# Graph attention, last layer: the order of one graph's work on three engines, a direct product for the last graph, and the order of the first product

**Profiler page.** The page is one execution under the profiler, slowest core; times in us unless marked ns, Lnnn a source line. Parts: engine busy times, 40 slices in busy tenths (PEclk is TensorE's granted clock), DMA queues, the critical chain, the costliest instruction groups (busy, mean ns, idle before and its releaser), DMA issues.

```text
span 364.3 us, 6624 instructions; the slowest of 8 cores (362.1 to 364.3 us)
## 1 busy us (share of the span) xinstructions
PE 354.2 (97%) x2264; PEld 311.4 (85%) x2264; DVE 301.9 (83%) x987; ACT 163.5 (45%) x365; POOL 146.2 (40%) x226
## 2 busy tenths in 40 slices
PE   6999999999999999999999999999999999999993
PEld 5998898898898898899789789789789789878882
DVE  4789899899978868899868699799599996549994
ACT  2533444244333243235356531434522647868990
POOL 3100780683480572690591000000000129636885
PEclk9999999999999999999999999999999999999997
DMA  7999940100200300210010004200000000001011
GB/s 184 313 273 270 135 114 3 65 0 2 66 2 13 118 1 7 72 52 2 2 55 12 0 1 130 67 2 0 2 0 0 3 0 2 1 4 43 24 45 65
DMA packets 9616, 19.55 MB, mean 54 GB/s; under 512 B 1648, under 2 KB 6640, under 8 KB 9456
## 3 DMA queue, kind: packets, MB, share of 16 engines
q1 hardware_dynamic: 9584, 19.14, 18.9%
HBM read 17.57 MB, written 1.57 MB: 53 GB/s over the span
## 4 chain that ended last, share of the span: by engine, by line
PE 93%; DVE 4%; DMA 1%; issue 1%; ACT 1%; SPq 0%; DVEq 0%
PE bank L118 22%; PE bank L120 21%; PE bank L119 21%; PE bank L363 5%; PE bank L433 4%; PE bank L434 4%; PE bank L555 3%; PE bank L636 3%; PE bank L402 2%; PE bank L622 2%; PE bank L653 2%; DMA features<-in_x 1%; DVE mixed L1127 1%; DVE h L1197 1%; PE bank L661 1%; PE bank L424 1%
## 5 line engine op out<-in xcount | busy, mean ns | idle before, releaser
L118 PE MATMUL bank<-weights_high,hT 128*128 128x384 f32 x288 | 101.4, 352 | 0.0
L120 PE MATMUL bank<-weights_high,hT 128*128 128x384 f32 x288 | 97.1, 337 | 0.0
L119 PE MATMUL bank<-weights_low,hT 128*128 128x384 f32 x288 | 96.7, 336 | 0.0
L118 PEld LDWEIGHTS bank<-weights_high,hT 128*128 128x128 f32 x288 | 54.3, 189 | 1.7 <-issue 0.8
L119 PEld LDWEIGHTS bank<-weights_low,hT 128*128 128x128 f32 x288 | 54.4, 189 | 0.9
L120 PEld LDWEIGHTS bank<-weights_high,hT 128*128 128x128 f32 x288 | 54.2, 188 | 0.0
L957 DVE TENSOR_TENSOR proj<-bank,directed_bias 128x384 f32<-128x384 f32 x72 | 38.9, 551 | 9.6 <-PE bank L120 9.3
L118 PE MATMUL bank<-hT,weights_high 128*128 128x512 f32 x108 | 44.2, 409 | 0.0
L120 PE MATMUL bank<-hT,weights_low 128*128 128x512 f32 x108 | 42.2, 390 | 0.0
L119 PE MATMUL bank<-hT,weights_high 128*128 128x512 f32 x108 | 42.1, 390 | 0.0
L732 ACT ACTIVATE h<-h,shift,rstd 128x384 f32<-128x384 f32 x24 | 17.0, 707 | 46.7 <-POOL shift L1377 46.7
(11 more groups left out here) (130 smaller groups left out, 754.0 us busy)
## 6 DMA issues: line engine op xcount, KB each, us to landing
raw_weights<-in_weights SPq DMA_DIRECT2D x17, 576.0 KB, 4.8
out<-features SPq DMA_DIRECT2D x8, 192.0 KB, 1.9
directed_bias<-in_directed_bias SPq DMA_DIRECT2D x1, 1152.0 KB, 15.8
features<-in_x SPq DMA_DIRECT2D x4, 192.0 KB, 4.0
features<-in_x SPq DMA_DIRECT2D x1, 768.0 KB, 11.0
raw_weights<-in_weights SPq DMA_DIRECT2D x3, 192.0 KB, 5.8
directed_bias<-in_directed_bias SPq DMA_DIRECT2D x3, 192.0 KB, 7.2
directed_gamma<-in_directed_gamma SPq DMA_DIRECT2D x1, 576.0 KB, 9.3
```

The costliest lines, as they stand in the source:

```text
L118: pe.matmul(out, left[0], right[0], start=start, stop=False)
L119: pe.matmul(out, left[0], right[1], start=False, stop=False)
L120: return pe.matmul(out, left[1], right[0], start=False, stop=stop)
```

**Old kernel.**

- median of 3 runs: 370.5 us (367.67 to 370.53)
- profiled execution, its own time: 366.04 us
- span of the slowest core (core 3): 364.3 us
- TensorE busy: 354.2 us, 97%
- VectorE busy: 301.9 us, 83%
- ScalarE busy: 163.5 us, 45%
- GpSimd busy: 146.2 us, 40%

**Task.**

```python
def _L3_gnn_ref(input_graph, adj, Wq, bq, Wk, bk, Wv, bv, beta):
    q = _split_heads(input_graph @ Wq + bq)        # 12 heads of 32
    k = _split_heads(input_graph @ Wk + bk)
    v = _split_heads(input_graph @ Wv + bv)
    scores = jnp.einsum('bhqd,bhkd->bhqk', q, k) / jnp.sqrt(HD)
    adj_e = adj[:, None, :, :]
    scores = scores + beta * adj_e
    scores = jnp.where(adj_e > 0, scores, -9e15)
    probs = jax.nn.softmax(scores, axis=-1)
    out = jnp.einsum('bhqk,bhkd->bhqd', probs, v)
    return out.transpose(0, 2, 1, 3).reshape(...)
...
h = jnp.maximum(_layernorm(x, axis=-1), 0.0)
x = x + _L3_gnn_ref(h, adj, ...)
```

**Patch.** In the attention layer TensorE now makes the outputs of the graph before ahead of the scores of the next graph, does the back transposes between the two sets of transposes, and has the fills behind the second set (two of them between the sets in the first two graphs). VectorE takes the outputs first, then the scores of one tile, the transposed probabilities, the other scores, and it finishes a graph before the second probabilities; the sums are found at the end of a graph's turn. One query-key fill goes to the other ring of banks.

The last graph is computed another way: the transposed probabilities are the stationary operand and the values, with a column of ones behind each head, the moving one. So the product comes out with nodes in the partitions and the sum of each head beside its output, in two banks of its own, half by half. It needs no copy, no back transposes and no sums by GpSimd. VectorE takes the reciprocals, scales and adds for each half.

At the start, the first product runs over all chunks with the high part of the weights first and the low parts after; some small VectorE work is reordered.

```diff
@@ -63,14 +64,13 @@
 
 FIRST_FILLS = [(0, what) for what in ("T0", "T1", "T2", "T3", "M0", "M1", "M2", "M3", "M4", "M5")]
 FILLS_BEFORE = [(n, f"{what}{g}") for g in range(GROUP) for n, what in ((0, "V"), (1, "T"))]
-FILLS_AHEAD = {2: [(1, "M2")]}
-FILLS_AFTER = {0: [(1, "M0")], 1: [(1, "M1")], 2: [(1, "M3")], 3: [(1, "M4")], 4: [(1, "M5")],
-               6: [(1, "V0")], 8: [(1, "V1")], 10: [(1, "V2")], 12: [(1, "V3")]}
+FILLS_BETWEEN = {0: [(1, "M0")], 1: [(1, "M2")]}
+FILLS_BEHIND = {0: [(1, "M1")], 1: [(1, "M3"), (1, "M4")], 2: [(1, "M5")], 3: [(1, "V0")], 4: [(1, "V1")], 5: [(1, "V2")], 6: [(1, "V3")]}
 RINGS = [FIRST_FILLS[bank::2] for bank in range(2)]
 RINGS += [[(0, "V1"), (0, "V3")], [(0, "V2")]]
 CONTEXT_BANKS = (2, 3)
-RINGS[0] += [(0, "V0"), (1, "T1"), (1, "T3"), (1, "M0"), (1, "M2"), (1, "M3"), (1, "M4"), (1, "M5"), (1, "V0"), (1, "V1"), (1, "V2"), (1, "V3")]
-RINGS[1] += [(1, "T0"), (1, "T2"), (1, "M1")] + [(n, f"O{g}") for n in range(HALVES) for g in range(GROUP)]
+RINGS[0] += [(0, "V0"), (1, "T1"), (1, "T3"), (1, "M0"), (1, "M2"), (1, "M4"), (1, "M5"), (1, "V0"), (1, "V1"), (1, "V2"), (1, "V3")]
+RINGS[1] += [(1, "T0"), (1, "T2"), (1, "M1"), (0, "O0"), (1, "M3")] + [(n, f"O{g}") for n in range(HALVES) for g in range(GROUP)][1:-1]
 
 
 LAST_GRAPH = (HALVES - 1, GROUP - 1)
@@ -141,6 +141,7 @@
         mix_bank, value_bank, score_bank = banks[2:4], [banks[i] for i in (4, 7, 2, 4)], banks[5:7]
         head_bank, probsT_bank = [banks[2], banks[3], banks[4], banks[7]], banks[5:7]
         fill_bank = ring_bank + probsT_bank
+        last_bank = [head_bank[0], head_bank[2]]
 
 
         ident, upper_t, lower_t, upper = (sb(n, [P, NODES]) for n in ("ident", "upper_t", "lower_t", "upper"))
@@ -158,7 +159,7 @@
         b_gamma, b_beta = sb("bilinear_gamma", [P, BILINEAR, FEATS]), sb("bilinear_beta", [P, BILINEAR, FEATS])
         v_bias, qk_bias = sb("v_bias", [P, FEATS]), sb("qk_bias", [P, 2, CHUNKS])
         minus_q_bias, edge, minus_edge = sb("minus_q_bias", [P, CHUNKS]), sb("edge", [P, 1]), sb("minus_edge", [P, 1])
-        head_value = sb("head_value", [P, HALVES, GROUP, HEADS, HEAD])
+        head_value = sb("head_value", [P, HALVES, GROUP, HEADS, WIDE])
         pre_stats, pre_mv = sb("pre_stats", [P, GROUP, 6]), sb("pre_mv", [P, GROUP, 2])
         pre_var, pre_rstd, pre_shift = (sb(n, [P, GROUP]) for n in ("pre_var", "pre_rstd", "pre_shift"))
         stats, mv = sb("stats", [P, GROUP, 6]), sb("mv", [P, GROUP, 2])
@@ -369,11 +371,20 @@
 
 
 
-            def wait_first_chunk(c):
-                if c < CHUNKS - 1:
-                    pe.wait_ge(first_low_done[c], 1)
-                else:
-                    pe.wait_ge(split_done, 1)
+            def first_product():
+
+                into, w = w_bank[0][:, 0:FEATS], [part[:, 0, :, :] for part in w_of(0)]
+                for c in range(CHUNKS):
+                    pe.wait_ge(*((first_high_done, c + 1) if c < CHUNKS - 1 else (high_done, 1)))
+                    for part in (0, 1):
+                        pe.matmul(into, hT_of(0, c, 0)[part], w[0][:, c, :], start=(c == 0 and part == 0), stop=False)
+                    if c == 0:
+                        transpose_h(0, 2)
+                        high_score(0, 1)
+                for c in range(CHUNKS):
+                    pe.wait_ge(*((first_low_done[c], 1) if c < CHUNKS - 1 else (split_done, 1)))
+                    last = pe.matmul(into, hT_of(0, c, 0)[0], w[1][:, c, :], start=False, stop=(c == CHUNKS - 1))
+                last.then_inc(proj_in_psum, 1)
 
             def project(t, g, matrices=range(MATS)):
                 pe.wait_ge(hT_ready, nth(t, g))
@@ -385,10 +396,6 @@
                     if g == 0 and n:
                         wait_weights(t, m)
                     for c in range(CHUNKS):
-                        if n == 0:
-                            if c == 1:
-                                high_score(0, 1)
-                            wait_first_chunk(c)
                         last = product(pe, w_bank[n % MATS][:, 0:FEATS], hT_of(t, c, g), [part[:, m, c, :] for part in w_of(t)],
                                        start=(c == 0), stop=(c == CHUNKS - 1))
                     last.then_inc(proj_in_psum, 1)
@@ -443,8 +450,7 @@
                 transpose_h(0, 1)
                 keep_clock(1)
                 high_score(0, 0)
-                project(0, 0, matrices=(0,))
-                transpose_h(0, 2)
+                first_product()
                 project(0, 1, matrices=(0,))
                 transpose_h(0, 3)
                 project(0, 2, matrices=(0,))
@@ -650,9 +656,25 @@
                 into = ring_of(n, f"O{g}")
                 for c in range(ROWS):
                     for j in range(ROW_TILES):
-                        last = pe.matmul(into[j * HEAD:(j + 1) * HEAD, c * NODES:(c + 1) * NODES], head_value[:, n, g, c * ROW_TILES + j, :],
+                        last = pe.matmul(into[j * HEAD:(j + 1) * HEAD, c * NODES:(c + 1) * NODES], head_value[:, n, g, c * ROW_TILES + j, 0:HEAD],
                                          probsT[:, g % 2, j, c, :], start=True, stop=True)
                 last.then_inc(outT_in_psum, 1)
+
+            def last_outputs(s):
+
+                n, g = LAST_GRAPH
+                if s == 0:
+                    pe.wait_ge(head_value_ready, nth(n, g))
+                    pe.wait_ge(ones_ready, 1)
+                    pe.wait_ge(heads_ready, GRAPHS * ROW_TILES)
+                for part, copied in enumerate((pT_ready_act, pT_ready_dve)):
+                    pe.wait_ge(copied, (GRAPHS - 1) * SETS + s + 1)
+                    for c in range(ROWS):
+                        j = s * TILES + part
+                        k = c * ROW_TILES + j
+                        last = pe.matmul(last_bank[s][:, k * WIDE:(k + 1) * WIDE], probsT[:, g % 2, j, c, :],
+                                         head_value[:, n, g, k, :], start=True, stop=True)
+                last.then_inc(last_in_psum, 1)
 
             def transpose_outputs(graph_nth):
                 n, g = graph_nth // GROUP, graph_nth % GROUP
@@ -662,22 +684,23 @@
                 last.then_inc(out_in_psum, 1)
 
             def attention():
-                for v in range(UNITS):
-                    if v % SETS == 0 and v + SETS < UNITS:
-                        head_scores(v // SETS + 1)
-                    for item in FILLS_AHEAD.get(v, ()):
+                for graph_nth in range(GRAPHS):
+                    if graph_nth:
+                        outputs(graph_nth - 1)
+                    if graph_nth + 1 < GRAPHS:
+                        head_scores(graph_nth + 1)
+                    for i in range(ROWS * TILES):
+                        transpose_prob(graph_nth * SETS, i)
+                    for item in FILLS_BETWEEN.get(graph_nth, ()):
                         fill(*item)
+                    if graph_nth:
+                        transpose_outputs(graph_nth - 1)
                     for i in range(ROWS * TILES):
-                        transpose_prob(v, i)
-                    if v >= SETS:
-                        if v % SETS == 0:
-                            outputs(v // SETS - 1)
-                        else:
-                            transpose_outputs(v // SETS - 1)
-                    for item in FILLS_AFTER.get(v, ()):
+                        transpose_prob(graph_nth * SETS + 1, i)
+                    for item in FILLS_BEHIND.get(graph_nth, ()):
                         fill(*item)
-                outputs(GRAPHS - 1)
-                transpose_outputs(GRAPHS - 1)
+                for s in range(SETS):
+                    last_outputs(s)
 
 
             pe.wait_ge(built, 7)
@@ -857,14 +880,13 @@
                     if g == 0:
                         pre_norm(FIRST_A + 1, (2, 3))
                     head_exponent(g // TILES, (g % TILES,))
-                for v in range(UNITS):
-                    for item in FILLS_AHEAD.get(v, ()):
-                        take(*item)
-                    take_probsT(v)
-                    if v + SETS < UNITS:
-                        head_exponent(v + SETS)
-                    for item in FILLS_AFTER.get(v, ()):
-                        take(*item)
+                for graph_nth in range(GRAPHS):
+                    for v, fills in ((graph_nth * SETS, FILLS_BETWEEN), (graph_nth * SETS + 1, FILLS_BEHIND)):
+                        take_probsT(v)
+                        if v + SETS < UNITS:
+                            head_exponent(v + SETS)
+                        for item in fills.get(graph_nth, ()):
+                            take(*item)
 
             def take_first_high(c):
                 at = first_chunk(c)
@@ -1034,9 +1056,9 @@
                 take_projection(0, 3, matrices=(0,))
                 split_low(0, 2)
                 take_projection(0, 0, matrices=(1,))
-                pre_norm_stats(1, 0)
                 take_projection(0, 1, matrices=(1,))
                 add_scores(0)
```

(80 more changed lines are left out.)

**Predicted.** The prediction took TensorE to bound the kernel. It summed -2.4 (tail) - 0.3 (last transposes) - 0.2 (start) + 0.5 (new order) = -2.4 us, giving 368.0 us, with a range of 364.0 to 370.6 us.

**Outcome.** Run time went up by 0.52%.

The kernel became slower: 369.84 us median (367.76 to 370.92, 20 runs) against 367.69 us (365.63 to 370.53, 20 runs) of the kernel before, measured beside it. The ratio is 1.0052, with a 95% interval of 1.0037 to 1.0067. On another chip the same two kernels gave 368.3 (10 runs) and 365.81 us (19 runs), ratio 1.0068 [1.0044, 1.0092].

The account below looks back on a forecast made before the run.

Parts of the forecast that it names:

- What bounds the kernel: In late graphs of the last layer TensorE is busy all 5.25 us, so the new order can't gain there.
- The cost of the new order: Inside the attention layer, a late graph was put at 5.25 to 5.5 us, losing 0.2 to 1 us over four graphs.
- The last two sets of transposes: Near the kernel's end, the sixth graph's outputs no longer stand between these two sets: 0.3 us more saved.
- The tail: From the start of the last transposes to the kernel's end: about 6.3 us instead of 8.75, 2.4 us saved.
- The mis-sized term: The last graph's products, after the last probability copy, were put at 0.8 us.
- The start: At the kernel's start, high products first can close only gaps like the 0.28 us one, so 0.2 us saved.
- The strongest way to the other side: Outputs and scores wait for ScalarE and VectorE, 0.6 us in each of seven graphs, ending at 372 us; no chance given.

**Why the prediction was wrong.**

The main cause of the slowdown is the new order of the attention layer: put alone into the old kernel it took 369.5 us against 366.06, ratio 1.0083 [1.0055, 1.0112], and in the traces it lengthens the stretch from the first head scores to the last transposes from 52.84 to 56.70 us. Most of that is two waits of TensorE, 1.7 us ahead of the first outputs and 1.2 us ahead of the fifth graph's scores. With both taken away the changed kernel took 365.67 us, ratio 0.9993 [0.9970, 1.0015], and the stretch 53.67 us.

The forecast of 368.0 us lies near the measured 369.84 by luck. It took 2.4 us off the 370.5 us that three executions of the kernel before had given, and the 20 beside the changed kernel gave 367.69. From that time the same sum gives 365.3 us, 4.5 us too low.

- **What bounds the kernel: right.** TensorE was busy for all of a late graph, and moving its work could gain nothing there. It didn't.
- **The cost of the new order, 0.2 to 1 us (0.5 in the sum): this step failed.** It walked the queues through one late graph and multiplied by four. That part was about right: a late graph takes 5.38 us instead of 5.25, and there are three such rounds between the fifth graph's scores and the last one's, so 0.4 us. But the first graphs, whose fills are query and key products, weren't walked through. The first outputs share a ring of banks with the second query product. The change moved them up until they come directly behind it, and ScalarE reads that product only after six exponentials (1.86 us). With only the banks of the first two query products exchanged, the kernel took 366.69 us where the changed one beside it took 368.3. The fifth graph's scores need the last query-key product, which had also moved to directly ahead of its use. Both waits come once. The measured cost of the order alone was 56.70 - 52.84 = 3.9 us up to the last transposes, of which 8.30 - 7.46 = 0.8 us comes back behind them: 3.0 us net, not 0.5.
- **The last two sets of transposes, 0.3 us closer together: right.** They start 1.86 us apart instead of 2.30 on six cores, and 1.7 us on the two others. The outputs between them are gone, and so is a wait of 0.6 us ahead of these outputs. In their place stand the back transposes of the graph before (0.5 us) and a new wait of 0.52 us for ScalarE's copy of the set before, which stands behind the last exponentials and the last value product.
- **What stays of the longer stretch with both waits away**, 53.67 - 52.84 = 0.8 us, is an estimate of 0.4 us from the three late rounds, 0.5 us of back transposes that used to run behind the last transposes, and 0.5 us of the new wait less 0.6 us of the old one. No kernel changed these one by one.
- **The tail, 2.4 us saved: right in kind, too large.** On core 5 it went from 8.30 to 7.00 us, 1.3 us less. Between the slowest cores of the two profiles it went from 8.75 to 6.84 us, where 6.3 was forecast. The mis-sized term is the product: 0.8 us was put down, the trace shows 2.61 to 2.77. So it ends 3.5 us after the last transposes start, and not 2.3. More than half of that is made good behind it: the first half's reciprocal, scaling and addition run while the product of the second half is still being made. Each of the 24 passes loads 128 columns of probabilities where the old form loaded 32 of values: 2.61 us / 24 = 109 ns a pass against 0.86 / 24 = 36. The Trainium skill, "TensorE: Matmul & The Clock Gate", section "LDWEIGHTS (loading the stationary operand)", gives a load as columns / 1.2 ns: by that an estimate of 107 ns for 128 columns and 27 ns for 32. The spacing of the passes in this trace agrees for 128 columns, though the record of one such load is 192 ns long and overlaps the next; for 32 columns the measured spacing is 36 ns and decides. Part of the tail's gain isn't the direct product's either: with the order alone the tail was already 7.46 us, since the graph before is finished earlier. Put alone into the old kernel the direct product gave 1.0001 [0.9967, 1.0034] in the time of the slowest core, while the tail was 1.1 us shorter in its trace.
- **The start, 0.2 us saved: not refuted.** Alone it gave 0.9987 [0.9968, 1.0005].
- **The strongest way to the other side** was said to be a wait in each of seven graphs, 0.6 us each. Its direction and its engine (ScalarE) were right; the form was wrong. There were two single waits of 1.7 and 1.2 us and almost nothing per graph.

Measured again beside each other on another chip, the two kernels let the account be closed. The stretch up to the last transposes grew by 56.68 - 52.84 = 3.8 us and the tail shrank by 8.30 - 7.00 = 1.3 us on core 5, so 2.5 us are lost, and the times differed by 368.3 - 365.81 = 2.5 us.

A cause that looked good and isn't the main one: in the first profile of the changed kernel two cores had a granted clock of 0.81 from 20 to 34 us, and reached the attention layer 2 to 3 us late. On another chip the changed kernel was 0.68% slower with a clock of 1.00 there on all cores of its profile. The three parts measured alone, -0.13%, +0.01% and +0.83%, add up to +0.71% without a clock term, each with an interval of 0.2 to 0.3% to either side. That low clock was no single event on the first chip: in 19 of the 20 runs of the changed kernel one of cores 0 to 3 had a mean clock under 0.992, and these four cores took 367.1 us at the median where cores 4 to 7 took 365.1. The kernel before was slower on that chip as well, 367.69 us against 365.81 to 366.06 on the two others, which fits a source in the chip and not in the change, but the clocks of its cores beside these runs weren't recorded. Whether the busier start makes such a stretch likelier stays open.

**What to carry to other kernels.**

When work is moved up in one engine's queue, walk through every stage in which the moved piece meets other neighbours, the first and last rounds above all, and not only the steady one: list what each piece needs (the bank before it in its ring, the operand last made) and where the reader of that stands in its own queue. Here the exchange of two banks gave back 1.6 us (368.3 to 366.69), and with one product read ahead of six exponentials as well, the kernel was level with the one before (ratio 0.9993). Take the time that a forecast starts from out of as many executions as the result will have: three of them gave 370.5 us here and 20 gave 367.69. When operands are swapped to save transposes, count the columns that are loaded per pass before the columns that stream.

**What the runs showed of the hardware.**

A matmul with 33 moving columns and a stationary operand of 128 columns is paced by the load: 24 passes take 2.61 us at a granted clock of 1.00, and the weight loads are busy for 2.76 us around them. On core 5 in the first profile of the changed kernel the same 24 passes took 3.15 us; its granted clock fell to 0.91 and then 0.50 in the middle of them, after TensorE had been busy all of the time since 358 us, and busy 0.95 us of the one before:

```profile
358.00:359.00 1.00, 1.00 (x11) 1.00 (x11) 0.52 (x1) 0.13 (x1) 0.34 (x1) 1.00 0.00 0
359.00:360.00 1.00, 1.00 (x10) 1.00 (x10) 0.64 (x3) 0.00 (x0) 0.00 (x0) 0.91 0.54 197
360.00:361.00 1.00, 1.00 (x5) 0.92 (x5) 0.27 (x1) 0.00 (x0) 0.00 (x0) 0.50 0.00 0
```

The lower clock from 20 to 34 us on cores 0 and 1 also came with TensorE busy for all of the stretch. So in both places the clock was low while the engine was busy. But the values differ: 0.50, which is 1.2 GHz, here, and a steady 0.81 for some 15 us there, while cores 2 to 7 had 1.00 with TensorE as busy. So a granted clock of 0.81 need not be a mean of the two levels; windows of 1 us tell which it is. On core 5 its last idle time before the fall was the 0.5 us wait of the last transposes, which ended at 357.05. The same fall shows in the tail of other cores, as in the kernel with both waits away, where core 4 had 0.52 from 358 to 360 us, but not on core 5 in the second profile of the changed kernel (1.00 up to 362 us). Why it comes on one core and not on another wasn't tried.
